# Values' matmuls with the exponentials as weights, the context turned behind them, and evictions moved between engines

### What is the reference?

```python
mod = (silu(c) @ wmod).reshape(8, 6, 1, 1024)
sa, ca, ga, sb, cb, gb = (mod[:, k] for k in range(6))     # ga, gb: size at least 0.25, sign kept
h = layernorm(x) * (1 + ca) + sa
Q, K, V = h @ wq + bq, h @ wk + bk, h @ wv + bv             # each reshaped to (B * 16, 2048, 64)
attn = softmax(einsum('bqd,bkd->bqk', Q, K) / sqrt(64))
ctx = einsum('bqk,bkd->bqd', attn, V).reshape(B, S, E)
o = layernorm(ctx @ wo + bo + h) * gamma + beta
x = x + ga * o
h = layernorm(x) * (1 + cb) + sb
w = softmax(h @ gate_w + gate_b); w = w * (w >= 0.1); w = w / w.sum()
out = x + gb * sum_e w[:, e] * (h @ expert_w[e] + expert_b[e])
```

### What does the change do?

The values' matmuls are turned round: 128 queries of the exponentials are the weights, and 65 columns of V are streamed. A step has 8 of these in place of 2, and the result has queries on partitions, sums in column 64 of each quarter of the bank. VectorE inverts the 4 columns of sums and multiplies on the way out of PSUM into a bf16 tile `ct`; the trip of the sums through DRAM (three transfers for each half head), the copy to `raw` and the later multiplication are gone. `ct` is turned into the context by a DMA transpose, for heads 0 and 1 and for the last by eight transposes on TensorE and a copy on VectorE. The evictions of V and of half of K that ScalarE did are VectorE's now. The sign and size of the gate GA are taken from a copy, so that the bank is freed sooner, and sums of the modulation, layer norms, units and loads get other places in the order.

```diff
 def units_of(h):
...
-        u += [("K", 1, j) for j in range(4)] + [("M", 2, 0), ("M", 2, 1)]
+        u += [("K", 1, 0), ("K", 1, 1), ("M", 2, 0), ("M", 2, 1), ("K", 1, 2), ("K", 1, 3)]
...
-        u += [("M", 5, 0), ("M", 5, 1), ("G", 0, 0)]
+        u += [("G", 0, 0), ("M", 5, 0), ("M", 5, 1)]
...
+    if h in (1, 2):
+        u = [("C", h - 1, 0)] + u
...
-SUMS = ([(0, s) for s in range(13, 29, 2)] + [(1, s) for s in (7, 12, 17, 22, 27)]
-        + [(2, s) for s in (2, 7, 11, 15, 19, 23)] + [(3, s) for s in (3, 7, 10, 13, 17)]
-        + [(4, 21), (4, 27)] + [(h, 27) for h in range(5, 11)])
+SUMS = ([(0, s) for s in (13, 15, 17, 27, 29)] + [(1, s) for s in (1, 2, 3, 6, 8, 24, 26, 28)]
+        + [(2, s) for s in (9, 11, 13, 18, 20, 22, 26, 28)] + [(3, s) for s in (7, 9, 13)]
+        + [(4, 17), (4, 28)] + [(h, 28) for h in range(5, 11)])
...
-    def recip_trip(q, j):
-        q.wait_ge(sem["chunk_free"], 2 * j + 2)
-        ...
-        q.dma_start(sumc[:, :], raw[j % 2][64:65, :]).then_inc(sem["sum_in"], 16)
-        q.wait_ge(sem["recip_done"], j + 1)
-        q.dma_start(rc_h.ap()[j % 2:j % 2 + 1, :].rearrange("a (p f) -> p (a f)", p=128), rc[:, :]
-                    ).then_inc(sem["recip_out"], 16)
-        ...
-        q.dma_start(rbc[0:64, :], rc_h.ap()[j % 2:j % 2 + 1, :].broadcast_to([64, DM])
-                    ).then_inc(sem["recip_in"], 16)
+    def turn_context(q, h):
+        q.wait_ge(sem["chunk_free"], 4 * h + 4)
+        q.dma_start_transpose(ctx[h % 2][:, :].rearrange("p (f t) -> p f t", f=NFC), ct[h % 2][:, :]
+                              ).then_inc(sem["ctx_in"], 16)
...
-    def take_values(q, u):
-        ...
-            q.activation(v4[:, 2 * (g % 2) + j // 2, 8 * (j % 2):8 * (j % 2 + 1), 0:64],
-                         MISC.rearrange("p (g d) -> p g d", g=8), AF.Copy)
...
+        if kind == "C":
+            q.wait_ge(sem["chunk_free"], 4 * g + 4)
+            for fc in range(NFC):
+                mm = q.transpose(cols(out.bitcast(BF16), fc, 128), cols(ct[g % 2], fc, 128), ident[:, :])
...
     def values(q, n):
...
         for i in range(2):
-            mm = q.matmul(PV[0:65, :], v4[:, h % 4, 2 * p + i, :], cols(PT[n % 4], i, 512), start=(p == 0 and i == 0),
-                          stop=(p == 7 and i == 1))
+            for b in range(4):
+                mm = q.matmul(pv3[:, b, :], cols(PT[n % 4], 4 * i + b, 128), v4[:, h % 4, 2 * p + i, :],
+                              start=(p == 0 and i == 0 and b == 0), stop=(p == 7 and i == 1 and b == 3))
...
     def evac(q, u):
...
-                sign_and_size(q, ps)
-                ...
+                q.tensor_copy(MOD[ACC[2]][:, half], ps).then_inc(sem["unit_free"])
...
+        if kind == "C":
+            q.tensor_copy(ctx[g % 2][:, :], ps.bitcast(BF16)).then_inc(sem["unit_free"])
...
-        if kind == "Q" or kind == "K" and g < 2:
+        if kind in "QK":
...
-        if kind == "V" and g == 0:
+        if kind == "V":
...
     def take_chunk(q, c):
-        j = c // 2
+        h, at = c // 4, CHUNK[c % 4]
         q.wait_ge(sem["chunk_done"], c + 1)
-        q.tensor_copy(cols(raw[j % 2], c % 2, 512)[0:65, :], PV[0:65, :]
-                      ).then_inc(sem["chunk_free"])
-
-    def invert(q, j):
-        q.wait_ge(sem["sum_in"], 16 * (j + 1))
-        q.reciprocal(rc[:, :], sumc[:, :]).then_inc(sem["recip_done"])
-
-    def context(q, j):
-        ...
-        for r in range(2):
-            q.tensor_tensor(cols(ctx[h % 2], j % 2, 512)[64 * r:64 * (r + 1), :],
-                            cols(raw[j % 2], r, 512)[0:64, :], cols(rbc, r, 512)[0:64, :], ALU.mult
-                            ).then_inc(sem["ctx_done"])
+        q.reciprocal(rc[:, :], pv3[:, :, 64])
+        if h >= 4 and c % 4 == 0:
+            q.wait_ge(sem["ctx_in"], 16 * (h - 3))
+        q.drain()
+        q.tensor_tensor(ct4[h % 2][:, 4 * (at % 2):4 * (at % 2) + 4, at // 2, :], pv3[:, :, 0:64],
+                        rc[:, :].unsqueeze(2).to_broadcast([128, 4, 64]), ALU.mult
+                        ).then_inc(sem["chunk_free"])
```

More of the change, by code:

```diff
@@ L37 @@
     "x_in0", "x_in1", "xr_in0", "xr_in1", "xn_out0", "xn_out1",
-    "sum_in", "recip_out", "recip_in", "hT_in", "h2T_in", "xf_in0", "xf_in1", "xf_in2", "out",
+    "ctx_in", "hT_in", "h2T_in", "xf_in0", "xf_in1", "xf_in2", "out",
     "const_done", "ident_done", "silu_done", "acc_step", "gamga_done",
     "unit_done", "unit_free", "qx_done", "score", "values", "exp_done", "chunk_done", "chunk_free",
-    "recip_done", "ctx_done", "ln1_stat", "ln1_rstd", "hb_done", "ln2_stat", "ln2_rstd",
+    "ln1_stat", "ln1_rstd", "hb_done", "ln2_stat", "ln2_rstd",
     "xrb_done", "xn_done", "ln3_stat", "ln3_rstd", "h2_done", "gmax_done", "gexp_done",
@@ L86 @@
 UNIT = {u: k for k, u in enumerate(ORDER)}
-SIZE = {"T": (8, 1), "Q": (16, 2), "K": (16, 2), "V": (8, 2), "O": (9, 2), "B": (8, 2), "M": (1, 1),
+SIZE = {"T": (8, 1), "C": (8, 1), "Q": (16, 2), "K": (16, 2), "V": (8, 2), "O": (9, 2), "B": (8, 2), "M": (1, 1),
         "E": (8, 2), "G": (NFC * GATED, 5)}
@@ L105, in pace @@
         for u, w in zip(some, wide):
-            if h == 14 and u[0] == "O":
-                m = max(m, BLOCKS * h + 10)
+            if h == 14 and u[0] in "MO":
+                m = max(m, BLOCKS * h + (7 if u[0] == "M" else 10))
             n = SIZE[u[0]][0]
@@ L116 @@
 QUOTA, ENDS = pace()
-SUMS = ([(0, s) for s in range(13, 29, 2)] + [(1, s) for s in (7, 12, 17, 22, 27)]
-        + [(2, s) for s in (2, 7, 11, 15, 19, 23)] + [(3, s) for s in (3, 7, 10, 13, 17)]
-        + [(4, 21), (4, 27)] + [(h, 27) for h in range(5, 11)])
-JOBS = ([("E", 0, 2), ("E", 0, 3), ("E", 0, 5), ("O", 0, 15), ("G", 0, 12), ("E", 0, 6),
+SUMS = ([(0, s) for s in (13, 15, 17, 27, 29)] + [(1, s) for s in (1, 2, 3, 6, 8, 24, 26, 28)]
+        + [(2, s) for s in (9, 11, 13, 18, 20, 22, 26, 28)] + [(3, s) for s in (7, 9, 13)]
+        + [(4, 17), (4, 28)] + [(h, 28) for h in range(5, 11)])
+JOBS = ([("E", 0, 2), ("C", 0, 15), ("E", 0, 3), ("E", 0, 5), ("O", 0, 15), ("G", 0, 12), ("E", 0, 6),
          ("G", 0, 13), ("E", 0, 7), ("E", 0, 8), ("E", 0, 9), ("G", 0, 14), ("E", 0, 10),
@@ L130 @@
 JOB = {j: k for k, j in enumerate(JOBS)}
-VALUES = [u for u in ORDER if u[0] == "V" and u[1] >= 1 or u[0] == "K" and u[1] >= 2]
 def build_program():
@@ L158, in build_program @@
     xn_h = nc.dram_tensor("xnew", [T, DM], F32, kind="Internal")
-    rc_h = nc.dram_tensor("recips", [2, DM], F32, kind="Internal")
     es = ExitStack()
@@ L199, in build_program @@
     xr = [sb("xr%d" % k, [128, DM], F32) for k in range(2)]
+    at_raw = place[0]
     raw = [sb("raw%d" % k, [128, DM], F32) for k in range(2)]
+    ct = [nc.alloc_sbuf_tensor_at("ct%d" % k, [128, DM], BF16, offset=at_raw + 2048 * k)
+          for k in range(2)]
     rbc = sb("rbc", [128, DM], F32)
@@ L222, in build_program @@
     gbias = sb("gbias", [128, NEXP], F32)
-    sumc = sb("sumc", [128, NFC], F32)
-    rc = sb("rc", [128, NFC], F32)
+    rc = sb("rc", [128, 4], F32)
     st6 = sb("st6", [128, 5 * 12], F32)
@@ L252, in build_program @@
     h2T4 = h2T[:, :].rearrange("p (t f s) -> p t f s", t=NT, f=NFC)
+    ct4 = [t[:, :].rearrange("p (f r d) -> p f r d", f=NFC, r=2) for t in ct]
+    pv3 = PV[:, 0:260].rearrange("p (b d) -> p b d", b=4)
     wp3 = wpad[:, :].rearrange("p (t c) -> p t c", t=NT)
@@ L288, in sync @@
         for h in range(NT):
-            if h > 0:
-                recip_trip(q, 2 * h - 1)
+            if h > 2:
+                turn_context(q, h - 1)
             if h >= 2:
                 x_out(q, h - 2)
-            if h >= 4:
+            if h >= 5:
                 h2_trip(q, h - 2)
-            recip_trip(q, 2 * h)
+            if h == 4:
+                h2_trip(q, 2)
             if h % 2 == 1 and h // 2 + 2 <= LAST:
@@ L306, in sync @@
                 h2_trip(q, 1)
-        recip_trip(q, 2 * NT - 1)
         for t in (NT - 2, NT - 1):
@@ L310, in sync @@
             h2_trip(q, t)
-        q.wait_ge(sem["ctx_done"], 4 * NT)
+        q.wait_ge(sem["job_done"], JOB[("C", 0, NT - 1)] + 1)
         for t in range(NT):
@@ L336, in x_next @@
                     ).then_inc(sem["x_in%d" % (t % 2)], 16)
-    def recip_trip(q, j):
-        q.wait_ge(sem["chunk_free"], 2 * j + 2)
-        if j >= 1:
-            q.wait_ge(sem["recip_done"], j)
-        q.dma_start(sumc[:, :], raw[j % 2][64:65, :]).then_inc(sem["sum_in"], 16)
-        q.wait_ge(sem["recip_done"], j + 1)
-        q.dma_start(rc_h.ap()[j % 2:j % 2 + 1, :].rearrange("a (p f) -> p (a f)", p=128), rc[:, :]
-                    ).then_inc(sem["recip_out"], 16)
-        q.wait_ge(sem["recip_out"], 16 * (j + 1))
-        if j >= 1:
-            q.wait_ge(sem["ctx_done"], 2 * j)
-        q.dma_start(rbc[0:64, :], rc_h.ap()[j % 2:j % 2 + 1, :].broadcast_to([64, DM])
-                    ).then_inc(sem["recip_in"], 16)
+    def turn_context(q, h):
+        q.wait_ge(sem["chunk_free"], 4 * h + 4)
```

(148 more changed lines are left out.)

### Where does the old version spend its time?

One profiled execution on the slowest core, in us unless ns is written; L12 is line 12 of the kernel. 1 busy time (PEld: TensorE's weight loads), 2 busy tenths in 40 slices (PEclk: granted clock), 3 DMA queues, 4 the chain that ended last, 5 costly groups with the idle time before them and its releaser, 6 DMA issues.

```text
span 1209.9 us, 16547 instructions; the slowest of 8 cores (1200.7 to 1209.9 us)
## 1 busy us (share of the span) xinstructions
PE 1125.4 (93%) x5964; PEld 499.1 (41%) x5964; DVE 652.2 (54%) x798; ACT 547.2 (45%) x673; POOL 97.9 (8%) x137
## 2 busy tenths in 40 slices
PE   0889798989999999999999899999999999999997
PEld 0444334424444444344443333444334444444443
DVE  4645565665654664557452645843465333333388
ACT  1047467877988988889888785000000000000000
POOL 1202010100000000000011112101101010000000
PEclk9899899999999999999999899999999999999999
DMA  8997553362222242322225634544403040201033
GB/s 255 177 222 166 138 132 114 92 145 70 65 94 80 61 115 63 88 62 54 54 52 115 112 56 106 115 148 70 70 1 53 18 70 1 70 1 70 1 123 156
DMA packets 81073, 110.49 MB, mean 91 GB/s; under 512 B 47937, under 2 KB 52033, under 8 KB 80994
## 3 DMA queue, kind: packets, MB, share of 16 engines
q1 hardware_dynamic: 55602, 67.40, 19.1%
q0 software_dynamic: 22272, 42.03, 18.3%
q10 hardware_dynamic: 3120, 0.01, 0.1%
HBM read 110.29 MB, written 16.91 MB: 105 GB/s over the span
## 4 chain that ended last, share of the span: by engine, by line
PE 73%; DVE 10%; DMA 9%; DVEq 5%; issue 2%; ACT 0%; SPq 0%; POOL 0%; ACTq 0%; POOLq 0%
PE P L715 31%; PE P L653 17%; PE P L637 8%; PE P L563 6%; PE P L574 4%; PE P L595 4%; DMA wv_sb<-wv 3%; DMA mod<-wmod 2%; DMA rbc<-recips 2%; DVE facc L1065 2%; DVEq L885 2%; DMA recips<-rc 1%; DVE xr L886 1%; DVE st L874 1%; DVE facc L1069 1%
## 5 line engine op out<-in xcount | busy, mean ns | idle before, releaser
L500 ACT ACTIVATE PT<-P 128x1024 bf16<-128x1024 f32 x512 | 498.1, 1022 | 167.2 <-PE P L639 145.4
L653 PE MATMUL P<-PT,Vt 128*65 128x512 bf16 x1024 | 274.2, 391 | 29.5 <-DVE raw L857 28.7
L1065 DVE SCALAR_TENSOR_TENSOR facc<-P,wgate,facc 128x1024 bf16<-128x1024 f32 x112 | 143.8, 1284 | 201.1 <-PE P L715 199.7
L653 PEld LDWEIGHTS P<-PT,Vt 128*65 128x65 bf16 x1024 | 94.3, 112 | 196.6 <-issue 144.4
L715 PE MATMUL P<-wv_sb,h2T 128*128 128x512 bf16 x512 | 115.1, 383 | 0.0
L715 PE MATMUL P<-wk_sb,h2T 128*128 128x512 bf16 x512 | 111.2, 379 | 0.0
L715 PE MATMUL P<-wo_sb,h2T 128*128 128x512 bf16 x512 | 110.8, 379 | 0.0
L715 PE MATMUL P<-wq_sb,h2T 128*128 128x512 bf16 x464 | 101.1, 379 | 0.0
L857 DVE COPY raw<-P 65x512 f32<-65x512 f32 x64 | 43.8, 684 | 84.2 <-PE P L653 83.9
L637 PE MATMUL P<-Qn,Kt 64*128 64x512 bf16 x256 | 83.4, 387 | 3.1 <-DVE Qx L833 1.9
L639 PE MATMUL P<-Qx,Kt 64*128 64x512 bf16 x256 | 83.5, 387 | 0.0
(11 more groups left out here) (131 smaller groups left out, 907.2 us busy)
## 6 DMA issues: line engine op xcount, KB each, us to landing
mod<-wmod POOLq DMA_DIRECT2D x32, 512.0 KB, 5.2
xin<-x SPq DMA_DIRECT2D x16, 512.0 KB, 6.4
mod<-wmod SPq DMA_DIRECT2D x16, 512.0 KB, 9.5
xr<-x SPq DMA_DIRECT2D x16, 512.0 KB, 4.3
rbc<-recips SPq DMA_DIRECT2D x32, 256.0 KB, 3.8
xnew<-xr SPq DMA_DIRECT2D x16, 512.0 KB, 5.1
wq_sb<-ew POOLq DMA_DIRECT2D x16, 256.0 KB, 6.2
wk_sb<-ew POOLq DMA_DIRECT2D x16, 256.0 KB, 5.5
```

Source lines behind the costliest of these rows:

```text
L500: q.activation(PT[n % 4][:, :], S[n % 3][:, :], AF.Exp, bias=-3.0, scale=0.125).then_inc(sem["exp_done"])
L653: mm = q.matmul(PV[0:65, :], v4[:, h % 4, 2 * p + i, :], cols(PT[n % 4], i, 512), start=(p == 0 and i == 0), stop=(p == 7 and i == 1))
L1065: q.scalar_tensor_tensor(acc, ps[:, :], w, acc, ALU.mult, ALU.add).then_inc(sem["job_free"])
```

### How long did it take before?

| what | value |
|---|---|
| time, median of 3 | 1212.07 us (1211.63 to 1212.58) |
| profiled execution's own time, and its span (slowest core) | 1211.47 us, 1209.9 us |
| busy over the span: PE, DVE, ACT | 1125.4, 652.2, 547.2 us |
| busy of PE, DVE and ACT from 300 to 620 us | 314.96, 179.98, 279.82 us of 320 |
| ScalarE's exponentials (L500), 512 | 498.1 us busy, 1022 ns each |
| values' matmuls (L653), 1024 | 274.2 us busy; PE idle ahead of them 29.5 us, 28.7 of it for the copy of the chunk (L857) |
| PE idle for the copy of the chunk, 115 to 300 us and 620 to 800 us | 14.8 and 8.4 us |
| copies of chunks out of PSUM (L857), 64 | 684 ns each |

### What was predicted before the run?

The prediction took TensorE to set the attention's pace, with ScalarE as the next limit. From 1211 us it took 110 - 25 + 5 = 90 us off, giving 1122 us, range 1098 to 1152.

### Faster or slower?

Faster: a run takes 7.7% less time than it did.

| what | before | after |
|---|---|---|
| time, median | 1211.21 us (1209.26 to 1212.58) | 1117.88 us (1116.58 to 1118.93) |
| ratio, 95% interval | | 0.9232 [0.9223, 0.9242] |
| span of the profiled execution's slowest core | 1209.9 us | 1115.0 us |
| busy over the span: PE, DVE, ACT | 1125.4, 652.2, 547.2 us | 1029.8, 642.7, 509.6 us |
| values' matmuls, busy | 274.2 us, 1024 of them | 171.1 us, 4096 of them |

A forecast was written before the change was run, and what follows sets the result against it.

The forecast's parts named there:

- 110 us off TensorE: Values' matmuls in the attention: 0.43 us less a block of two steps, over 256 blocks, 110 us off the path.
- 25 us given back: Loss set against the 110 us: about 25 us for new waits and the head at ScalarE's pace.
- 5 us of old waits regained: TensorE's waits for the chunk's copy: about 5 us taken back from 28.7 us.
- a load of 128x128 weights hides behind a short stream: Values' matmuls: loads hide down to some 29 ns, so 16 pairs with 65 columns take 0.46 us a block.
- not all of it arrives: Attention: of 110 us off TensorE's path, about 25 us is lost to new waits and the head at ScalarE's pace.
- head 14, as one already at ScalarE's pace: Head 14, with little filler, is already at ScalarE's pace; its loss is within the 25 us given back.
- ScalarE comes next and has room only without the evictions: Attention: ScalarE's exponentials need 1.94 us a block against TensorE's 1.95; without evictions of V and K it has room, hardly more.
- VectorE's later evictions make new waits: VectorE, behind layer norms, must empty a unit's bank some 1.0 instead of 1.4 us after its end; within the 25 us.
- The strongest way to a slower kernel: Values' matmuls: loads not hidden, 56 ns a pair, block gains nothing, VectorE's added waits make 1222 us; slower given 0.05.

### Why was the prediction right?

The main cause: TensorE set the pace of the attention, and the turned matmuls let it stream 1040 columns in a block where it streamed 2048. A block's values take 0.50 us and not 0.89 us, and a head in the middle of the attention lasts 33.7 us and not 39.3 us. With the old shape put back into the changed kernel, the kernel took 1184 us against 1118, so 66 of the 93 us hang on the shape while the rest of the change is in place; with the new shape alone put into the kernel before, it took 1165 us against 1211, so 46 us come from the shape alone. The 20 us between these are gained only by both together.

The forecast was 1122 us, with 110 us off TensorE, 25 us given back and 5 us of old waits regained. It came out at 1117.9 us. Point by point:

- **That a load of 128x128 weights hides behind a short stream, at some 29 ns a pair: right.** It was read from two places of the old trace that had such pairs, transposes with 128 columns (0.61 us for eight, tail included; 56 ns from one to the next, (0.61 - 0.219) / 7 with the 219 ns of a single one) and the gate with 8 columns. The gate's 29 ns hold the step to the next matmuls; by the length of its stretch a pair takes 25 ns, (0.62 - 0.166) / 18 with the 166 ns of a single one. The pair with 65 columns measured 31 ns (0.50 us / 16). The block saves 0.39 and not 0.43 us, so 256 blocks make 100 us and not 110. The page "TensorE: Matmul & The Clock Gate" of the Trainium skill, section "Back-to-back issue gap", gives 81 ns as the sustained spacing of pairs of load and matmul with 128 columns and 56 ns for a single matmul; the trace has 56 ns for the pairs, and the measurement decides.
- **That not all of it arrives: right, but the loss was larger, 34 us of 100.** With the old shape put back, the difference in each stage is what the shape brings there: 10.8 us in heads 0 to 4, where five heads would give 31 us (5 x 16 x 0.39); 47.7 us in heads 5 to 13 of 56; 6.4 us in heads 14 and 15 of 12.5. So it arrives in the middle, where TensorE is full, and mostly not at the start, where TensorE stands behind sums, evictions and transfers, nor in head 14 (34.5 us against 35.4 us with the old shape), whose filler is small; head 15 takes 5.4 of its 6.2 us. A part of the loss can be TensorE's clock: from 100 to 700 us what its granted clock lacks to 1.00 adds up to some 10 us in the changed kernel, and to 1.6 us with the old shape put back. The forecast had named head 14, as one already at ScalarE's pace, and not the first heads. That reading of head 14 does not hold for the head as a whole: it lasted 42.4 us before, and from 660 to 700 us ScalarE was busy for 29.86 of 40 us; there TensorE stood 3.79 us for a chunk and then ran at a granted clock of 0.50 for some 7 us.
- **That 5 us of waits would be regained: far too small, 27 us.** The changed kernel with the old shape is 27 us faster than the kernel before, although it streams as much. 21 of these lie in heads 1 to 4 and 14 and 15. VectorE had stood 35 us behind transfers of the sums' trip, and TensorE's waits for a chunk to be emptied went from 28.7 us to 9.4 us with the old shape (to 15.7 us with the new one, so this term alone measured 13 us). After such waits the granted clock had fallen from 1.00 to 0.50, which can make up to some 12 of the 27 us (an estimate from the granted clock; no run parts it from the waits). The new order of work alone is worth 14 us: with the old order put back the kernel took 1132 us. The forecast counted busy time of VectorE and did not price what VectorE waits for in program order.
- **That ScalarE comes next and has room only without the evictions: right in kind, small in size.** With the evictions put back on ScalarE the kernel took 1123 us, 5 us more. ScalarE is then busy for 270.4 of 280 us, TensorE waits for no other engine there, and a head lasts 34.5 us against 33.7; but heads 1 to 4 get 4.7 us shorter in all.
- **That VectorE's later evictions make new waits: right, with a cause that had not been seen.** In heads 5, 7, 9 and 11 TensorE waited 1.45 us for a chunk, because GpSimd's addition of 128x1024 now fell on VectorE's scaling of the layer norm, which lasted 3.00 us in place of 1.28 us; in head 4 it fell on the centring (2.50 us). Before the change the scaling lasted 1.28 us in every head. With the addition started six exponentials later the kernel took 1109.5 us.
- **The strongest way to a slower kernel, loads that do not hide, so that a pair costs 56 ns and a block gains nothing: did not occur;** a pair measured 31 ns.

So the mechanism of the main term was right, but that the sum came within 4 us of the truth is luck, because two errors nearly cancelled: 66 us from the shape where 110 - 25 = 85 stood, and 27 us from the rest where 5 stood. In steps: the kernel before, 1211 us; the new shape, 1165 us; without the trip of the sums and with the evictions on VectorE, in the old order, 1132 us; with the new order, 1118 us. What the trip, VectorE's passes, the turning of the context and the evictions are worth singly among those 33 us is open.

### What carries over to other kernels?

When both operands of a matmul can be the weights, compare the streamed columns, and look in the trace for pairs that already run with few columns: they tell whether the loads hide, which here decided 100 us of TensorE's work. Price the gain by stages: it arrives where that engine is full, and elsewhere the waits of engines that work in program order decide. After an engine becomes faster, look for instructions that suddenly last longer, since work of two engines that never met before may now coincide. And a wait of TensorE can cost more than its length, when the granted clock falls after it: read the clock of the stretch behind each long wait.

### What did the runs show of the hardware?

- VectorE's operation on two inputs from SBUF and GpSimd's addition on two inputs from SBUF hardly ran side by side. VectorE's scaling lasted 3.00 us (1.28 us alone) when it started during the addition, and the addition 2.49 us (2.12 us alone) when it started during VectorE's operation before. The page "SBUF — State Buffer" of the Trainium skill, section "Who interferes with whom", says that a VectorE instruction with two SBUF inputs contends with a GpSimd instruction that reads SBUF, through a port pair that is an exclusive lock, and that the order of issue decides which of the two is held up. The trace agrees: 380.14 to 383.14 us for VectorE is some 1.9 us of standing behind the addition, which ends at 382.04 us, and then about 1.1 us. That is 0.2 us less than the scaling takes alone, so a little of it ran beside the addition, or the ends are rough by that much.
- A pair of a 128x128 bf16 load and 65 streamed columns costs 31 ns at a granted clock of 1.00. Four matmuls of 512 columns in a row last 1.03 us and one alone 0.38 us, which makes 0.42 ns a column ((1.03 - 0.38) / 3 / 512), so 65 columns are 27 ns by that pace. The 4 ns above that are some 16 us over 4096 pairs (4096 x 0.004); whether the load or the issue makes them was not separated.
- TensorE's granted clock fell from 1.00 to 0.50 (2.4 to 1.2 GHz) with its longer waits. In the kernel before, after 3.79 us without work, four values' matmuls took 1.68 us where they take 0.89 us at 1.00.
